# A scan and mixture-of-experts block: the expert bias carried by a row of the contraction, and element 2's experts spread over other banks

**Trace summary.** One profiled execution on the slowest core, in us unless ns is written; L12 is line 12 of the kernel. 1 busy time (PEld: TensorE's weight loads), 2 busy tenths in 40 slices (PEclk: granted clock), 3 DMA queues, 4 the chain that ended last, 5 costly groups with the idle time before them and its releaser, 6 DMA issues.

```text
span 199.9 us, 3015 instructions
## 1 busy us (share of the span) xinstructions
PE 175.3 (88%) x984; PEld 100.6 (50%) x984; DVE 174.8 (87%) x300; ACT 127.2 (64%) x282; POOL 122.4 (61%) x95
## 2 busy tenths in 40 slices
PE   8699996469865889899898999999999999899993
PEld 7269761024220134433465556566565666677761
DVE  0795999999999999969999979988898796699994
ACT  2487669998945445866578486567578473334552
POOL 0051339559964957976799999999999591200000
PEclk9999996559755558965899999999999999999999
DMA  5900334923511021050010417400000000001020
GB/s 190 352 17 3 92 92 134 358 68 105 160 50 52 0 71 37 1 156 0 3 56 0 107 43 183 144 0 0 0 3 2 0 0 5 0 26 50 28 84 26
DMA packets 18368, 13.49 MB, mean 67 GB/s; under 512 B 1864, under 2 KB 17712, under 8 KB 18224
## 3 DMA queue, kind: packets, MB, share of 16 engines
q1 hardware_dynamic: 17024, 12.19, 20.3%
q10 hardware_dynamic: 1328, 1.10, 1.8%
HBM read 9.08 MB, written 4.19 MB: 66 GB/s over the span
## 4 chain that ended last, share of the span: by engine, by line
PE 30%; POOL 20%; DVE 19%; issue 15%; ACT 8%; DMA 6%; POOLq 1%; SPq 1%; DVEq 0%; ACTq 0%
PE work L1154 10%; POOL state L581 9%; DVE state L852 7%; DVE du_ps L843 4%; DMA ctx<-ctxt 3%; PE du_ps L1067 3%; PE y_ps L1111 3%; PE du_ps L1035 3%; ACT da L632 2%; PE delta_ps L1067 2%; PE work L1051 2%; POOL vals_rest L499 2%; ACT gate_z L647 2%; DVE x L969 2%; DVE relus L921 2%
## 5 line engine op out<-in xcount | busy, mean ns | idle before, releaser
L581 POOL TENSOR_TENSOR state<-state,c_rep 128x1024 f32<-128x1024 f32 x31 | 73.3, 2373 | 17.8 <-DVE state L852 17.6
L852 DVE TENSOR_TENSOR_SCAN state<-da,du_ps 128x512 f32<-128x512 f32 x64 | 77.3, 1210 | 0.1
L632 ACT ACTIVATE da<-delta_ps,a_neg 128x256 f32<-128x256 f32 x128 | 53.2, 472 | 18.9 <-PE delta_ps L1067 14.8
L1154 PE MATMUL work<-ew,xnt 128*128 128x256 f32 x256 | 64.8, 385 | 0.4
L843 DVE TENSOR_TENSOR du_ps<-du_ps,b_rep 128x512 f32<-128x512 f32 x64 | 43.6, 682 | 7.2 <-PE du_ps L1067 5.7
L1154 PEld LDWEIGHTS work<-ew,xnt 128*128 128x128 f32 x256 | 44.6, 193 | 9.8 <-DVE relus L921 2.0
L736 ACT ACTIVATE relus<-work,mask 128x256 f32<-128x256 f32 x50 | 23.8, 475 | 31.2 <-PE work L1154 25.4
L1067 PE MATMUL du_ps<-stack,spread 96*128 96x512 bf16 x60 | 27.4, 457 | 11.4 <-DVE state L852 9.5
L1067 PE MATMUL delta_ps<-stack,spread 96*128 96x512 bf16 x60 | 27.5, 459 | 0.0
L1111 PE MATMUL y_ps<-state,gather 128*32 128x256 f32 x256 | 23.6, 451 | 0.0
L1067 PEld LDWEIGHTS du_ps<-stack,spread 96*128 96x128 bf16 x60 | 6.3, 104 | 29.9 <-DVE state L852 17.0
(11 more groups left out here) (104 smaller groups left out, 211.2 us busy)
## 6 DMA issues: line engine op xcount, KB each, us to landing
turn<-parts SPq DMA_DIRECT2D x9, 256.0 KB, 2.6
stack<-turn SPq DMA_DIRECT2D x18, 128.0 KB, 2.9
ew<-ew_in SPq DMA_DIRECT2D x1, 2048.0 KB, 8.0
xs<-x_in ACTq DMA_DIRECT2D x1, 1024.0 KB, 8.4
out<-x SPq DMA_DIRECT2D x8, 128.0 KB, 1.7
turn<-parts SPq DMA_DIRECT2D x6, 128.0 KB, 1.9
stack<-turn SPq DMA_DIRECT2D x12, 64.0 KB, 2.2
ctx<-ctxt SPq DMA_DIRECT2D x2, 256.0 KB, 4.5
```

The costliest lines, as they stand in the source:

```text
L581: nc.gpsimd.tensor_tensor(strips, strips, c_wide, ALU.mult).then_inc(scaled, 1)
L632: ins = nc.scalar.activation(da[:, m % DA_RING, cols], delta_ps[:, m % 2, cols], ACT.Exp, scale=a_neg[:, at:at + 1])
L852: nc.vector.tensor_tensor_scan(state[:, m // NU % RING, cols], da[:, m % DA_RING, :], du_ps[:, m % DU_RING, :], 0.0, ALU.mult, ALU.add).th ...
L1154: ins = nc.tensor.matmul(ps, xnt[:, b, t, k, :], ew[:, k, cols], start=(k == 0 and rows), stop=(k == 1))
```

**Timings so far.**

- time of the kernel, median of 3 runs: 204.21 us (202.06 to 204.81)
- the profiled execution: its own time: 201.7 us
- the profiled execution: span: 199.9 us
- busy in the span: PE, VectorE, ScalarE, GpSimd: 175.3, 174.8, 127.2, 122.4 us
- window 100 to 120 us: PE, VectorE, GpSimd busy of 20 us: 18.58, 18.81, 19.58 us
- window 120 to 140 us: PE, VectorE, GpSimd busy of 20 us: 19.85, 18.32, 19.48 us
- window 140 to 160 us: PE, VectorE, GpSimd busy of 20 us: 19.13, 17.18, 16.92 us
- window 180 us to the end: PE, VectorE, ScalarE busy: 16.07, 16.51, 8.93 us
- granted TensorE clock, 60 to 80 us and 100 to 180 us: 0.60 and 1.00

**Computes.**

```python
def _layernorm(x, axis=-1, eps=1e-05):
    m = jnp.mean(x, axis=axis, keepdims=True)
    v = jnp.var(x, axis=axis, keepdims=True)
    return (x - m) / jnp.sqrt(v + eps)

def _L0_ffn_ref(x, gate_w, gate_b, expert_w, expert_b):     # x (4, 256, 256), E = 8, K = 2
    gate_logits = jnp.einsum('nsd,de->nse', x, gate_w) + gate_b
    _, top_idx = jax.lax.top_k(gate_logits, K)
    all_out = jax.nn.relu(jnp.einsum('nsd,edo->nseo', x, expert_w) + expert_b)
    sel = jnp.take_along_axis(all_out, top_idx[..., None], axis=2)
    return sel.mean(axis=2)

# _L0_xattn_ref: a selective state-space scan of 256 steps over ctx_1024, 256 channels x 16 states,
# gated by silu(_layernorm(x)):
#   state = state * exp(d_t * A) + d_t * u_t * B_t;  y_t = sum over states of state * C_t
x = x + jnp.tanh(g_xattn[0]) * _L0_xattn_ref(ctx_1024, _layernorm(x, axis=-1), ...)
x = x + jnp.tanh(g_ffn[0]) * _L0_ffn_ref(_layernorm(x, axis=-1), L0_ffn_gate_w, L0_ffn_gate_b,
                                         L0_ffn_expert_w, L0_ffn_expert_b)
return x
```

**Change tried.** The normalized rows of an element sum to zero over the 256 channels. So with row 0 of every expert's weights subtracted from all its rows, row 0 of the weights becomes zero and column 0 of the normalized input is not needed. The change sets that column to one and puts the bias in row 0 of the shifted weights. Each unit is then two matmuls and one masked Relu, for all 64 units, with no bias matmul and no addition on VectorE. The shift of the expert weights is one DMA that GpSimd issues behind step 2's multiplication by C: it adds the negated row 0, read from DRAM and repeated over 128 partitions, to the 2 MB of weights in SBUF. The row gets there by a load of 8 KB, a negation on GpSimd and a store of 8 KB. The bias row (8 KB) is loaded behind it. The gate's weights are shifted in the same manner by one subtraction on GpSimd. What made the bias rows before (five small operations and a memset on GpSimd, three small DMAs, eight repeated loads of 128 KB) is gone. Beside that, element 2's 16 units are spaced over 10 banks, not 12, so that 10 of them and not 8 fall inside the loop; the residual of element 0 comes at bank 5, not 6, the transposed y of element 2 at bank 3, not 4, element 1's choice at bank 11, not 10, and two preparations of element 3 a bank sooner.

```diff
--- before.py
+++ after.py
@@ -64,7 +64,7 @@
 COLS = {}
 _at = 0
 for _name, _n in (("conv_w", H * DC), ("conv_b", H), ("dt_b", H), ("a_log", H * NK * NJ), ("d", H), ("g", 2),
-                  ("gate_b", NE), ("gate_w", 2 * NE), ("iota", NE), ("power", NB * H)):
+                  ("gate_b", NE), ("gate_w", 2 * NE), ("gate_w0", 2 * NE), ("iota", NE), ("power", NB * H)):
     COLS[_name] = slice(_at, _at + _n)
     _at += _n
 NCOLS = _at
@@ -77,7 +77,7 @@
 PREPARE = (
     (("dt_lo", -16), ("b_rep", -16), ("c_rep", -15), ("dt0", -14), ("dt1", -15), ("soft", -14), ("delta", -12), ("high", -11), ("rest", -11), ("mid", -9), ("low", -8)),
     (("dt_lo", -27), ("b_rep", -25), ("c_rep", -23), ("dt0", -22), ("dt1", -22), ("soft", -21), ("delta", -18), ("high", -17), ("rest", -17), ("mid", -12), ("low", -8)),
-    (("dt_lo", -26), ("b_rep", -25), ("c_rep", -24), ("dt0", -23), ("dt1", -22), ("soft", -20), ("delta", -18), ("high", -17), ("rest", -17), ("mid", -12), ("low", -10)),
+    (("dt_lo", -26), ("b_rep", -26), ("c_rep", -24), ("dt0", -23), ("dt1", -23), ("soft", -20), ("delta", -18), ("high", -17), ("rest", -17), ("mid", -12), ("low", -10)),
 )
 BUSY_AHEAD = 30
 BUSY_INPUT = 30
@@ -86,15 +86,16 @@
 
 Z_BANK = 4
 
-FINISH = ((("gate", 4), ("yt", 4), ("residual", 6), ("normalize", 8), ("xt", 9), ("logits", 10), ("choose", 13)),
-          (("gate", 4), ("yt", 5), ("residual", 6), ("normalize", 7), ("xt", 8), ("logits", 9), ("choose", 10)),
-          (("gate", 2), ("yt", 4), ("residual", 5), ("normalize", 7), ("xt", 8), ("logits", 9), ("choose", 10)))
+FINISH = ((("gate", 4), ("yt", 4), ("residual", 5), ("normalize", 8), ("xt", 9), ("logits", 10), ("choose", 13)),
+          (("gate", 4), ("yt", 5), ("residual", 6), ("normalize", 7), ("xt", 8), ("logits", 9), ("choose", 11)),
+          (("gate", 2), ("yt", 3), ("residual", 5), ("normalize", 7), ("xt", 8), ("logits", 9), ("choose", 10)))
 UNITS_FROM = (14, 14, 10, 14)
-UNITS_IN = (15, 13, 12, 13)
+UNITS_IN = (15, 13, 10, 13)
 UNITS_LATE = (8, 0, 0, 0)
 FINISH_LAG = 4
 
 FINISH_BEHIND = (1, 2, 10, 11)
+SHIFT_STEP = 2
 AHEAD_OF_C = ('low',)
 
 AHEAD = (("yt", 1), ("residual", 0), ("xt", 3), ("logits", 1), ("choose", 0))
@@ -130,11 +131,6 @@
     if late:
         return {NE // 2 - 1: [("fold_late", b, tile)], NE - 1: [("combine", b, tile)]}.get(e, [])
     return {NE // 2 - 1: [("fold", b, tile)], NE - 3: [("add", b, tile)], NE - 1: [("sum", b, tile)]}.get(e, [])
-
-
-def biased_by_vector(b, unit):
-
-    return b == NB - 1 and 0 < unit < UNITS - 1
 
 
 def schedule():
@@ -207,6 +203,7 @@
             return es.enter_context(nc.semaphore(name))
 
 
+        negated = nc.dram_tensor("negated", (1, NE * DI), F32).ap()
         turn = nc.dram_tensor("turn", (NB, PARTS, 2, H, P, L), BF16).ap()
 
 
@@ -217,11 +214,11 @@
         vec = sb("vec", [P, NCOLS])
         ident = sb("ident", [P, P])
         spread = sb("spread", [PARTS * STRIP, NK, P], BF16)
+        first = sb("first", [P, NE * DI // P])
         gather = sb("gather", [P, NK, STRIP])
         direct = sb("direct", [P, DIRECT, NJ, P])
         xs = sb("xs", [P, NB, H, L])
         ew = sb("ew", [P, 2, NE * DI])
-        eb = sb("eb", [P, NE * DI // P])
 
         a_exp = sb("a_exp", [P, H * NK * NJ])
         a_neg = sb("a_neg", [P, H * NK * NJ])
@@ -231,12 +228,10 @@
         stats = sb("stats", [P, NB * H, 6])
         moments = sb("moments", [P, NB * H, 2])
         var_eps = sb("var_eps", [P, NB * H])
+        gate_w = sb("gate_w", [P, 2, NE])
         rstd = sb("rstd", [P, NB * H])
         neg_mean = sb("neg_mean", [P, NB * H])
         neg_mean_rstd = sb("neg_mean_rstd", [P, NB * H])
-        ebp = sb("ebp", [P, PARTS, NE * DI // P], BF16)
-        eb_rest = sb("eb_rest", [P, NE * DI // P])
-        eb_rows = sb("eb_rows", [P, NE * DI], BF16)
         ones = sb("ones", [P, P], BF16)
         conv = sb("conv", [P, H, NB * L])
         u = sb("u", [P, NB, H, L])
@@ -286,13 +281,13 @@
 
         ld_ctx = [sem(f"ld_ctx{q}") for q in range(NB // PAIR)]
         ld_w, ld_xp, ld_vec, ld_sel, ld_x = sem("ld_w"), sem("ld_xp"), sem("ld_vec"), sem("ld_sel"), sem("ld_x")
-        ld_direct, ld_bias = sem("ld_direct"), sem("ld_bias")
-        masked = sem("masked")
-        ld_eb, ld_ew, eb_moved = sem("ld_eb"), sem("ld_ew"), sem("eb_moved")
+        ld_direct, ld_bias, ld_first = sem("ld_direct"), sem("ld_bias"), sem("ld_first")
+        ew_shifted, gate_shifted = sem("ew_shifted"), sem("gate_shifted")
+        ld_ew, first_negated, negated_out = sem("ld_ew"), sem("first_negated"), sem("negated_out")
         turned_out = [sem(f"turned_out{part}") for part in range(PARTS)]
         turned_in = [sem(f"turned_in{n}") for n in range(H + NB - 1)]
         stored = sem("stored")
-        ones_made, eb_split, eb_cleared = sem("ones_made"), sem("eb_split"), sem("eb_cleared")
+        ones_made, xn_ones = sem("ones_made"), sem("xn_ones")
         z_vars, z_rstd, z_bias = sem("z_vars"), sem("z_rstd"), sem("z_bias")
         z_gated = sem("z_gated")
         tanh_done, a_exped, a_made = sem("tanh_done"), sem("a_exped"), sem("a_made")
@@ -356,14 +351,6 @@
             tile = b * NT + t
             return conv[:].rearrange("p h c -> p (h c)")[:, tile * DI:(tile + 1) * DI]
 
-        def bias_rows(e):
-
-            if e < NB:
-                return gate_z[:, e // H, e % H, :]
-            if e < NB + 2:
-                return conv[:].rearrange("p h c -> p (h c)")[:, (e + 2) * DI:(e + 3) * DI]
-            return ctx[:, (e - NB) * DI:(e - NB + 1) * DI]
-
         def open_slot(pe, *item):
             k = order[item]
             if k >= WORK:
@@ -411,6 +398,8 @@
             sp.dma_start(direct[:], direct_in).then_inc(ld_direct, 16)
             sp.dma_start(ident[:], ident_in).then_inc(ld_sel, 16)
 
+            sp.dma_start(first[:], ew_in[0, 0, :].rearrange("(p j) -> p j", p=P)).then_inc(ld_first, 16)
+
             def turn_parts(b):
 
                 if b >= 2:
@@ -434,37 +423,26 @@
                     sp.dma_start(stack[part * STRIP:(part + 1) * STRIP, b % 2, which, groups],
                                  source).then_inc(turned_in[parcels(b, n) - 1], 16)
 
-            def repeat_bias():
-
-                sp.wait_ge(in_ready, H * NB // PAIR)
-                sp.wait_ge(u_done, NB)
-                sp.wait_ge(yz_done, 2)
-                for e in range(NE):
-                    row = eb_in.rearrange("(e q) j -> e (q j)", e=NE)[e:e + 1, :]
-                    sp.dma_start(bias_rows(e), row.broadcast_to([P, DI])).then_inc(ld_bias, 16)
-
             def store(b, t):
                 sp.wait_ge(res_done, updates(b, t))
                 sp.dma_start(out[b, t * P:(t + 1) * P, :], x1[:, b, t, :]).then_inc(stored, 16)
 
             turn_parts(0)
             sp.dma_start(ew[:], ew_in).then_inc(ld_ew, 16)
-
-            sp.wait_ge(eb_split, 5)
-            sp.wait_ge(eb_cleared, 1)
-            for part in range(PARTS):
-                sp.dma_start(eb_rows[part:part + 1, :], ebp[:, part, :]).then_inc(eb_moved, 16)
+            sp.wait_ge(first_negated, 1)
+            sp.dma_start(negated.rearrange("o (p j) -> (o p) j", p=P), first[:]).then_inc(negated_out, 16)
             for tasks in SCHEDULE:
                 for task in tasks:
                     if task[0] == "low":
                         turn_parts(task[1])
-                    if task[0] == "gate" and task[1] == NB - 2:
-                        repeat_bias()
+                    if task == ("gate", 0):
+                        sp.wait_ge(ew_shifted, 16)
+                        sp.dma_start(ew[0:1, 0, :], eb_in).then_inc(ld_bias, 16)
                     if task[0] in ("combine", "finish"):
                         store(task[1], task[2])
                     if task[0] == "onto" and task[2] % NE == NE - 1:
                         store(task[1], task[2] // NE)
-            sp.wait_ge(ld_bias, 16 * NE)
+            sp.wait_ge(ld_bias, 16)
             for arrived in turned_in:
                 sp.wait_ge(arrived, 16 * PARTS * 2)
             sp.wait_ge(stored, 16 * NB * NT)
@@ -473,20 +451,20 @@
         def _(pool):
             nc.gpsimd.memset(ones[:], 1.0).then_inc(ones_made, 1)
 
-            pool.wait_ge(ld_eb, 16)
-            nc.gpsimd.tensor_copy(ebp[:, 0, :], eb[:]).then_inc(eb_split, 1)
-            pool.wait_ge(eb_split, 1)
-            nc.gpsimd.tensor_tensor(eb_rest[:], eb[:], ebp[:, 0, :], ALU.subtract).then_inc(eb_split, 1)
-            pool.wait_ge(eb_split, 2)
-            nc.gpsimd.tensor_copy(ebp[:, 1, :], eb_rest[:]).then_inc(eb_split, 1)
-            pool.wait_ge(eb_split, 3)
-            nc.gpsimd.tensor_tensor(eb[:], eb_rest[:], ebp[:, 1, :], ALU.subtract).then_inc(eb_split, 1)
-            pool.wait_ge(eb_split, 4)
-            nc.gpsimd.tensor_copy(ebp[:, 2, :], eb[:]).then_inc(eb_split, 1)
-            nc.gpsimd.memset(eb_rows[:], 0.0).then_inc(eb_cleared, 1)
+            nc.gpsimd.memset(xn[:, :, 0:1], 1.0).then_inc(xn_ones, 1)
```

(75 more changed lines are left out.)

**Effect.** Slower: a run takes 1.3% more time than it did.

The changed kernel took 205.79 us (median of 6 runs, 203.84 to 209.97), the kernel before beside it 203.12 us. The ratio is 1.0128 with a 95% interval of 1.0073 to 1.0183: slower by 1.3%, or 2.6 us, where 201.0 us and a gain were forecast. Some executions of these kernels run 1.5 to 4 per cent longer than the fastest of the same kernel, and every ratio in this document leaves them out, while the times in us are medians of all executions. The profiled execution took 203.84 us, its span is 202.0 us (before: 199.9).

The account below looks back on a forecast made before the run. From about 117 us TensorE bounds, VectorE and GpSimd close behind; in the tail TensorE almost alone. 1.3 + 1.9 - 0.9 + 1.8 - 1.0 = 3.1 us gained, 204.2 to 201.1 us; predicted 201.0, range 197.6 to 204.2 us.

Parts of the forecast that it names:

- the price of the transfer: From about 44 us, the accumulating DMA delays GpSimd's subtraction and competes with the transfer of the parts: 1 us lost.
- strongest way to the other side: Accumulation much slower than plain load holds element 1's parts back 8 us or more: about 209 us; slower by over 2%, 0.09.
- The two units moved from tail to loop: Two element 2 units move into the loop's full last banks: 1.9 us gained in the tail, 0.9 us lost.
- this lag: In the tail, element 3's mask stands at 180.1 us, its first unit leaves at 182.0 us: 1.9 us gained.
- A bias matmul was priced at 0.11 us: TensorE time per biased unit: 0.98 us with a bias matmul against 0.87 us without.
- taking them out of the loop at 1.3 us: About 28 units from 117 us to loop end save 3.1 us of TensorE; 1.3 us counted, GpSimd being busy.
- what it put at 1.8 us: In the last 16 units, VectorE's additions held TensorE up by 2.0 us; 1.8 us counted as gained.

**Why the prediction was wrong.**

**The main cause.** The kernel became 1.3% slower because of the accumulating transfer that shifts the expert weights. It was issued at 43.8 us, just before the three bfloat16 parts of element 1 are stored to DRAM and gathered back, and took 15.7 us. The store of the low part, 2.6 us before, took 9.95 us beside it, TensorE had element 1's first bank 7.8 us later, and VectorE, which had had no gap there, idled 4.8 us. Two opposite experiments show it: without the transfer the changed kernel took 0.985 of the kernel before (interval 0.981 to 0.990) and its loop was 5.4 us shorter; and the kernel before with nothing added but such a transfer, of zeros, and the 8 KB row that it reads took 1.022 of its time (1.018 to 1.027), with a loop 4.7 us longer.

**The step that failed: the price of the transfer.** The prediction saw the collision, at the right time and with the right victim, and named it as its strongest way to the other side, but priced it at 1 us in its sum. The measured term is 5.4 us, and that turns 3.1 us gained into a loss. Two quantities were not read. One is the length of the transfer: the plain load of the same 2 MB took 8.0 us in the trace before, and the accumulating one takes 15.7. Written plainly at the same place it landed in 9.0 us and VectorE had no gap, and the time was 0.992 of the kernel before. The Trainium skill bears on this in "Collectives: The Full Stack", section "The bandwidth ceiling: the fold count and why AG ≠ RS ≠ AR": a reducing transfer is not slow for its addition, but because it reads two sources where a copy reads one. There it is an account of collectives between memories; here the accumulation onto SBUF held the DMA engines 11.2 us where the plain write held them 6.3 us, a factor of 1.8, which is near the two reads for one, but no run here shows that the reads are the reason. The other quantity is the slack: the chain of waits held the store of the low part, which says nothing of how much later it could have come. VectorE's timeline says it: about 3.5 us. The strongest way to the other side was the mechanism that came about, but its own figures, a delay of 8 us in which all engines wait and a time of 209 us, took no slack off: the delay was 7.8 us, and VectorE idled 4.8 us for it.

**Why a store of 256 KB waits for 2 MB.** In the changed kernel the middle and the low part landed 0.5 and 2.2 us behind the end of the accumulation, and with the plain transfer the high part landed with that transfer too, in 8.64 us. The Trainium skill, "DMA: Bandwidth & Descriptors", section "SWDGE vs HWDGE vs iDMA", says that each DMA engine serves its queues in turn. The trace of the changed kernel agrees. From 53 to 57 us (queue: packets, MB, share of the 16 engines), GpSimd's queue and SyncE's:

```profile
q0 software_dynamic: 98, 0.80, 96.2%
q1 hardware_dynamic: 98, 0.05, 6.3%
```

The two queues sent one packet for one. But a packet of the large transfer is 8 KB and one of the hand-over's transfers 0.5 KB, so SyncE's queue moved a sixteenth of what GpSimd's did, 0.05 MB in 4 us, where SyncE's queue by itself, in the kernel before, sent 0.32 MB in 1.5 us (52 to 53.5 us). Turns would also say why accumulating is worse: each large packet held its engine about 0.66 us, and 0.37 us in the plain transfer (an estimate from the engine time above and 272 packets). Turns do not explain one thing: from 49 to 52 us GpSimd's queue sent 75 packets and SyncE's none, though the store of the middle part had been issued at 48.5 us. That stays open, and no run changed the size of the packets.

**The two units moved from tail to loop.** In the kernel before, the first unit of element 3 left its slot 1.9 us after the mask of that element was ready, because units of element 2 stood ahead of it. The prediction took this lag as gained once two units and eight bias matmuls are gone from there, against 0.9 us lost in the loop. With no transfer at all and the schedule of the kernel before, the loop took 142.9 us and the tail 30.5 us; with the new schedule 144.4 and 30.0 us. So the new schedule, of which this move is a part, saves 0.5 us and costs 1.5 us. The step went wrong in taking the mask as fixed. With the new schedule a third unit stands ahead of the last gathering matmuls, VectorE waits 2.1 us for them instead of 0.8, and the mask is ready 13.7 us after the last multiplication by C, not 12.6. The lag is gone, but the first unit of element 3 leaves its slot 13.8 us after that multiplication instead of 14.2 us: the tail now waits for the mask instead of for the units. That the mask comes at a fixed moment was an assumption; it sits behind the same TensorE queue as the units that were moved. The ratios agree in direction: 0.980 with the old schedule against 0.985 with the new one without a transfer, whose intervals overlap, and 0.983 against 0.993 with the transfer issued later.

**What held.** A bias matmul was priced at 0.11 us, and taking them out of the loop at 1.3 us: without transfer and new schedule the loop is 1.6 us shorter than before (142.9 against 144.5 us). Bias matmuls and VectorE's additions out of the tail: 2.6 us (33.1 to 30.5 us). Of these ten bias matmuls are 1.1 us by that price, eight of which the prediction had counted in its 1.9 us. The rest, 1.5 us, is what it put at 1.8 us, from weight loads that waited 2.0 us for VectorE. The whole, from the profiled executions: 1.6 us gained in the loop, 2.6 in the tail and 0.5 by the new schedule; 1.5 lost by the new schedule in the loop and 5.4 by the transfer. That is 2.2 us lost, against 2.1 us between the spans.

**What to carry to other kernels.**

A large transfer that looks free, because nothing needs its data for 50 us, is priced by the small transfers that it meets: find each hand-over through DRAM in its flight, and issue it behind the last one. Here a change of one number, from step 2 to step 5, took the kernel from 1.013 to 0.993 of its time before, and the schedule of the kernel before put back as well took it to 0.983. A row on the chain of waits does not tell its slack; read in the timeline of the busiest engine when the data is first asked for. And before crediting a wait that "goes", check whether what it waited for stands in the same queue as what is moved.

**What the runs showed of the hardware.**

- A transfer of 2 MB from a repeated row in DRAM onto SBUF landed in 15.7 us accumulating (13.2 us when issued behind step 5, with less traffic beside it) and in 9.0 us plain. The Trainium skill, "DMA: Bandwidth & Descriptors", section "Anatomy of one DMA — SWDGE (gpsimd) path", gives 2.0 us plus the bytes at 436 GB/s; for 2.10 MB that is an estimate of 6.8 us, and the plain transfer here, with other traffic beside it, took 2.2 us more. The accumulating one took over twice the estimate.
- Beside it a store of 256 KB with packets of 0.5 KB took 9.95 to 11.5 us and not 2.6 us. From 53 to 57 us the two queues sent 98 packets each, of 8 KB and of 0.5 KB.
- Issuing it occupied GpSimd for 1.4 us accumulating and 0.9 us plain.
- VectorE's SCALAR_TENSOR_TENSOR of 128x512 in the softplus of element 2 began while GpSimd's multiplication by C was under way, and in all eight profiled kernels it ended 0.55 to 0.56 us behind that multiplication; its length went from 1.35 to 2.84 us with the time at which the multiplication ended.
